# A decoder layer: the remainder pass of the attention scores over 64 rows in place of 128, and one copy of the keys' remainder in place of two

## What was changed

GpSimd writes the keys' remainder once, into the rows in which the rounded queries lie, and not into the other half. The remainder matmul of the scores contracts over these 64 rows alone: rows 0 to 63 for the first head of a pair, 64 to 127 for the second. The product of the two remainders is no longer computed. In steps of more than 512 keys both matmuls with `k_hi` now come ahead of both with `k_lo`.

```diff
@@ parts (GpSimd)
-                if what == "k":
-                    for h in range(2):
-                        i = pool.tensor_tensor(lo[h][own[h], at], new[own[h], :], hi[h][own[h], at].bitcast(F32), ALU.subtract)
-                    i.then_inc(k_lo_own, 1)
-                    pool.wait_ge(k_lo_own, nth)
+                into = own if what == "k" else other
                 for h in range(2):
-                    i = pool.tensor_tensor(lo[h][other[h], at], new[own[h], :], hi[h][own[h], at].bitcast(F32), ALU.subtract)
+                    i = pool.tensor_tensor(lo[h][into[h], at], new[own[h], :], hi[h][own[h], at].bitcast(F32), ALU.subtract)
                 i.then_inc(lo_ready, 1)
@@ scores (TensorE)
-                for n0 in range(0, n, 512):
-                    w = min(512, n - n0)
-                    last = n0 + w == n
-
-                    for r, k in enumerate((k_hi, k_lo)):
-                        pe.matmul(sc[:, at + n0:at + n0 + w], q_parts[b][h][:, i * P:(i + 1) * P], k[b][h][:, n0:n0 + w],
-                                  start=(r == 0), stop=(r == 1 and not last))
+                spans = [(n0, min(512, n - n0)) for n0 in range(0, n, 512)]
+                for n0, w in spans:
+                    pe.matmul(sc[:, at + n0:at + n0 + w], q_parts[b][h][:, i * P:(i + 1) * P], k_hi[b][h][:, n0:n0 + w],
+                              start=True, stop=False)
+                for n0, w in spans:
+                    pe.matmul(sc[:, at + n0:at + n0 + w], q_parts[b][h][half_rows[h], i * P:(i + 1) * P],
+                              k_lo[b][h][half_rows[h], n0:n0 + w], start=False, stop=n0 + w != n)
 
                 pe.matmul(sc[:, at + n - P:at + n], identb[:], causal[:], start=False, stop=True
                           ).then_inc(scores_done, 1)
```

More of the change, by code:

```diff
@@ L283, in decoder_layer @@
         w_hi_ready, w_lo_ready = sem("w_hi_ready"), sem("w_lo_ready")
-        parts_begun, k_hi_own, k_lo_own = sem("parts_begun"), sem("k_hi_own"), sem("k_lo_own")
+        parts_begun, k_hi_own = sem("parts_begun"), sem("k_hi_own")
         o_stored, x3_loaded, x_again = sem("o_stored"), sem("x3_loaded"), [sem("x_again_first"), sem("x_again_second")]
```

## The computation

```python
def _L0_attn_ref(x, Wq, Wk, Wv, bq, bk, bv, Wo, bo):
    q = jnp.einsum('bse,hed->bhsd', x, Wq) + bq[None, :, None, :]
    k = jnp.einsum('bse,hed->bhsd', x, Wk) + bk[None, :, None, :]
    v = jnp.einsum('bse,hed->bhsd', x, Wv) + bv[None, :, None, :]
    scores = jnp.einsum('bhsd,bhtd->bhst', q, k) / jnp.sqrt(jnp.float32(DH))
    causal = jnp.tril(jnp.ones((seq_len, seq_len), dtype=bool))
    scores = jnp.where(causal[None, None, :, :], scores, -jnp.inf)
    attn = jax.nn.softmax(scores, axis=-1)
    out = jnp.einsum('bhst,bhtd->bhsd', attn, v)
    out = out.transpose(0, 2, 1, 3).reshape(x.shape[0], seq_len, NUM_HEADS * DH)
    return out @ Wo + bo
```

## The kernel as it stood

| | us |
|---|---|
| kernel before, median of 3 runs | 1447.46 |
| the profiled execution | 1448.71 |
| span of the profiled execution | 1447.1 |
| TensorE matmuls busy (PE) | 1292.6 (89%) |
| VectorE busy (DVE) | 1047.4 (72%) |
| ScalarE busy (ACT) | 835.1 (58%) |
| GpSimd busy (POOL) | 517.9 (36%) |
| PE busy from 250 to 350 us | 91.75 |
| POOL busy from 250 to 350 us | 61.49 |

### Its profile

How to read it: one execution, slowest core, us unless ns; L and a number is a source line. 1 busy time by engine, 2 the same in 40 slices (tenths; PEclk the granted TensorE clock), 3 DMA queues, 4 the chain that set the end, 5 groups by cost and what they waited for, 6 DMA issues and landing times.

```text
span 1447.1 us, 28634 instructions
## 1 busy us (share of the span) xinstructions
PE 1292.6 (89%) x9118; PEld 1158.7 (80%) x9118; DVE 1047.4 (72%) x2183; ACT 835.1 (58%) x1877; POOL 517.9 (36%) x553
## 2 busy tenths in 40 slices
PE   4689999999999999998778998999778999999997
PEld 2478777877877878777657887887678999999997
DVE  5377676777777767777657777777564888888888
ACT  2377777777777777777524333334242666666651
POOL 4656675656666665654010000000044000000036
PEclk9799999999999999999979999999679999999999
DMA  6201001010101001010431111110054576766644
GB/s 205 73 1 41 31 15 40 29 40 24 31 29 40 15 29 40 30 30 16 121 92 38 42 41 42 41 41 7 15 197 164 188 219 218 225 221 220 223 142 144
DMA packets 120266, 122.97 MB, mean 85 GB/s; under 512 B 20482, under 2 KB 109078, under 8 KB 120086
## 3 DMA queue, kind: packets, MB, share of 16 engines
q1 hardware_dynamic: 116374, 111.81, 24.8%
q0 software_dynamic: 3840, 10.49, 2.3%
HBM read 93.31 MB, written 28.97 MB: 85 GB/s over the span
## 4 chain that ended last, share of the span: by engine, by line
PE 55%; POOL 15%; DVE 14%; issue 7%; ACT 6%; DMA 1%; SPq 0%; DVEq 0%; ACTq 0%; POOLq 0%
PE acc L1521 11%; PE sc L1507 11%; PE acc L1340 8%; POOL arena_r L626 6%; PE acc L1306 5%; PE tp L1367 4%; PE acc L1459 4%; POOL arena_r L622 3%; PE sc L1321 3%; ACT arena_r L1116 3%; DVE arena_r L762 3%; PE acc L1488 2%; POOL x_sorted L680 2%; POOL arena_r L611 2%; PE sc L1406 2%
## 5 line engine op out<-in xcount | busy, mean ns | idle before, releaser
L762 DVE TENSOR_TENSOR arena_r<-tp,arena_r 128x512 fp32r<-128x512 f32 (+3 forms) x384 | 202.0, 553 | 131.7 <-ACT arena_r L1116 125.7
L753 DVE TENSOR_REDUCE arena<-sc 128x1 f32<-128x128 f32 (+7 forms) x256 | 192.7, 753 | 51.6 <-PE sc L1324 48.2
L1108 ACT ACTIVATE arena<-sc,arena 128x128 f32<-128x128 f32 (+7 forms) x256 | 190.0, 742 | 47.0 <-DVE arena L753 46.9
L1367 PE MATMUL tp<-ident,arena 128*128 128x128 f32 x1152 | 179.4, 282 | 38.3 <-DVE arena_r L762 38.3
L1321 PE MATMUL sc<-arena_r 128*128 128x512 f32 (+3 forms) x768 | 194.8, 362 | 2.8 <-ACT arena L1108 2.6
L1222 ACT ACTIVATE arena<-sc,b1T 128x256 f32<-128x256 f32 x248 | 104.1, 471 | 156.4 <-PE sc L1507 143.2
L1521 PE MATMUL acc<-arena_r 128*128 128x256 f32 x1488 | 189.5, 288 | 5.3 <-DVE arena_r L995 5.3
L1116 ACT ACTIVATE arena_r<-tp 128x512 fp32r<-128x512 f32 (+3 forms) x384 | 176.3, 490 | 29.9 <-PE tp L1367 24.8
L1521 PEld LDWEIGHTS acc<-arena_r 128*128 128x128 f32 x1488 | 184.5, 196 | 5.5 <-issue 5.5
L1340 PE MATMUL acc<-arena_r 128*128 128x256 f32 (+1 forms) x1280 | 176.5, 285 | 4.8 <-DVE x_sb L771 4.8
L626 POOL TENSOR_TENSOR arena_r<-wo_sb,arena_r 64x512 fp32r<-64x512 f32 x128 | 164.3, 1283 | 8.8
(11 more groups left out here) (195 smaller groups left out, 2391.3 us busy)
## 6 DMA issues: line engine op xcount, KB each, us to landing
arena<-in_L_ffn_exp_w_dram SPq DMA_DIRECT2D x23, 1024.0 KB, 5.7
arena<-in_L_ffn_exp_w_dram SPq DMA_DIRECT2D x46, 512.0 KB, 3.8
x_sb<-row_inverses SPq DMA_DIRECT2D x32, 256.0 KB, 3.9
attention_out<-x_sb SPq DMA_DIRECT2D x16, 512.0 KB, 2.7
arena<-attention_out SPq DMA_DIRECT2D x16, 512.0 KB, 4.0
x_sorted<-zero_rows SPq DMA_DIRECT2D x46, 128.0 KB, 2.1
arena<-x_sorted SPq DMA_DIRECT2D x23, 256.0 KB, 3.5
y_sorted<-arena SPq DMA_DIRECT2D x23, 256.0 KB, 5.6
```

Source lines behind the costliest of these rows:

```text
L753: v.tensor_reduce(neg_max[:, s % 2:s % 2 + 1], sc[:, (s % 2) * 1024:(s % 2) * 1024 + n], AX.X, ALU.max, negate=True).then_inc(max_done, 1)
L762: v.tensor_tensor(probT_lo[h][:, t0:t0 + m, at], tp[k][:, 0:m * P].rearrange("p (a b) -> p a b", b=P), probT_hi[h][:, t0:t0 + m, at].bitca ...
L1108: act.activation(prob[s % 2][:, 0:n], sc[:, (s % 2) * 1024:(s % 2) * 1024 + n], ACT.Exp, bias=neg_max[:, s % 2:s % 2 + 1], accum_out=row_s ...
L1367: tr = pe.transpose(tp[k][:, r * P:(r + 1) * P], prob[h][:, (t0 + r) * P:(t0 + r + 1) * P], ident[:])
```

## Forecast, written ahead of the run

TensorE was taken to set the pace in attention, about 58 to 710 us. From 1447.5 us: + 46 for row-form changes, - 8 absorbed in waits, - 5 prologue, - 8 steady turns = 1472 us, range 1434 to 1498 us.

## Timing with the edit

Change in run time: +2.3%.

| | us |
|---|---|
| kernel before, median of 4 runs | 1446.84 (1442.86 to 1448.95) |
| changed kernel, median of 4 runs | 1479.56 (1477.09 to 1484.5) |
| ratio, with its 95% interval | 1.0234 [1.0199, 1.0269] |
| the profiled execution after | 1480.05 |
| its span | 1478.4 |

The account below looks back on a forecast made before the run.

Parts of the forecast that it names:

- Halving the rows saves TensorE nothing: Attention's score matmuls: their number and columns stay the same, so 64 rows in the remainder pass save TensorE no time.
- Each score step pays twice, on entering the narrow form and on leaving it: Attention's 256 score steps: TensorE seems to empty itself at each change between 128 and 64 rows, 512 changes.
- The size of it: 512 changes at 0.09 us, 46 us, of which 8 us fall into waits that exist: Score steps in attention: row-form changes add 46 us, some 8 us of it hidden in existing waits.
- The prologue gives back 5 us: Before the first scores: GpSimd drops subtractions of 2.6 us for each of two key halves, while ScalarE waits for it.
- The steady turns give back 8 us, out of 13 us in which ScalarE waited for GpSimd: Attention's steady turns: of ScalarE's 13.0 us of waits in 12 pieces, 8 us count as real time, TensorE being close behind.
- The strongest case for the other side: Attention: 64 rows leave matmul overlap unchanged, all GpSimd waits vanish, 5 + 13 = 18 us, 1429 us; faster by over 0.5%: 0.27.

## Afterwards

### Why the prediction was right

The changed kernel was forecast at 1472 us, slower, and took 1479.56 us, against 1446.84 us for the kernel before. The direction and the mechanism held; the size came out near because errors in it cancelled, and one term failed. The main cause of the loss is that TensorE hardly overlaps matmuls across a change between 128 and 64 rows, 512 times in the kernel: its 256 score steps took 69 us longer, of which 40 us reached the time. With TensorE's half of the change alone (the second score pass over 64 rows, both copies of the remainder still written) the kernel took 1488.23 us against 1446.16 us, 42 us more. With the same matmuls in an order that changes the row form 768 times in place of 512, it took 1525.46 us, and with the new order but 128 rows everywhere 1447.00 us.

Point by point:

- **Halving the rows saves TensorE nothing.** Right. A weight load took 184 ns with 64 rows and 192 ns with 128, and the 64-row score matmuls were no shorter than the 128-row ones (404 ns against 375 ns in the mean). For the weight load the Trainium skill says so in "TensorE: Matmul & The Clock Gate", section "LDWEIGHTS (loading the stationary operand)": the weight's columns set the time, not the contraction. The trace agrees.
- **Each score step pays twice, on entering the narrow form and on leaving it.** Right, and read before the change from transposes in the prologue, where one over 26 rows behind one over 128 rows started 0.38 us behind it and full ones followed each other every 0.22 us. After the change the weight load of the 64-row matmul started 0.07 us before the modelled end of the wide matmul, where before the loads of both passes ran ahead of their matmuls. The weight queue stood idle 61.7 us before these loads. The Trainium skill states this in "TensorEngine Tiling (Array Packing)", section "Tiling Modes", among the key properties: "Changing tiling mode (not just tile) drains the TensorE". The trace agrees, as 768 changes cost 46.6 us more than 512 with the same matmuls.
- **The size of it: 512 changes at 0.09 us, 46 us, of which 8 us fall into waits that exist.** The direction was right, and both terms were too small. The steps got 69 us longer in the trace, 0.13 us a change. The prologue of the kernel before had shown 0.16 us, and the prediction cut this to 0.09 us since weight loads were slow there and about half as long in attention. That was a misreading: the row below has four weight loads of the prologue in 0.72 us, 0.18 us each, as long as those of the scores. And not 8 but about 29 us were absorbed: with TensorE's half alone the steps got 70 us longer, and the stretch from the first to the last scores 40.5 us (650.6 to 691.1 us). TensorE's waits for VectorE before the transposes shrank from 38.3 to 19.0 us in the changed kernel, and its idle time in the whole stretch from 53.7 to 28.5 us. So the net of this term was 40 us where 46 - 8 = 38 was forecast: two errors that nearly cancel, which is luck.

```profile
15.23 0.72 PEld L1270 LDWEIGHTS sc<-ident,arena 128*128 128x128 f32 x4
```

- **The prologue gives back 5 us.** Right: the first scores began at 52.9 us in place of 58.0 us. GpSimd worked there without a pause and ScalarE waited for it, so each pair of subtractions taken away (2.6 us) came off the end.
- **The steady turns give back 8 us, out of 13 us in which ScalarE waited for GpSimd.** This step failed. With one copy alone, and 128 rows kept, those 13 us of waits vanished and the stretch of the scores got 3.5 us shorter; the kernel took 1441.87 us, 4.3 us less. TensorE's own waits before the transposes went only from 38.3 to 35.2 us, so ScalarE's waits mostly did not reach the engine that sets the pace. In the changed kernel even the 3.5 us are not to be had: with slower turns the waits vanish whether GpSimd writes one copy or two, and the stretch lasted 690.6 us with one and 691.1 us with two. The term was worth 0.5 us.
- **The rest.** The forecast had no term for what follows the last scores. It took 734.9 us in place of 738.5 us, with the same instructions, and 737.7 and 738.4 us with either half of the change alone. I ran nothing on this. The granted clock there reads 0.90 and 0.82 in the first two stretches of 30 us, against 0.85 and 0.81 before, so it may be the clock's; that is argued, not shown.

By the traces the sum is -5.1 + 40.0 - 3.6 = 31.3 us; the forecast had -5 + 38 - 8 = 25 us. The miss of 7.6 us in the time is about the size of the term for the steady turns.

The strongest case for the other side, that 64 rows change nothing in how matmuls overlap, would have given 1429 us. It failed twice: the overlap is lost, and of its 18 us for the waits for GpSimd the 5 us of the prologue came, while the 13 us of the steady turns were worth 3.5 us at best.

### What to carry to other kernels

Rows left out of one matmul in a stream of full ones bought nothing here and broke the stream: before such a change, count how often the row form alternates and take the price from a place in the trace where it already does, as it stands: 0.16 us there was nearer to the 0.13 us measured than 0.09 us was. Where the narrow form is wanted only to spare another engine work, zero the unused rows once and keep 128 rows; here that, with the product of the remainders left out all the same, took the kernel to 1441.87 us, where the 64-row form took it to 1479.56 us. A wait of an engine that does not set the pace is an upper bound: 13.0 us of ScalarE's waits for GpSimd were worth 3.5 us, and nothing once the turns were slower.

### What the runs showed of the hardware that was not expected

The price of a change is not one number. The two changes of a step cost 0.23 to 0.29 us together, at every length of the step. With wide and narrow matmuls alternating in the longer steps, two more changes in the middle of the step cost 0.40 us (medians of 1.35, 1.46, 1.58 and 1.69 us for 640, 768, 896 and 1024 keys, against 0.95, 1.07, 1.19 and 1.29 us). The starts within a step say where the time goes. In the steps of 1024 keys of the kernel before each matmul from the third on starts 0.23 to 0.24 us behind the one ahead. In the changed kernel the first narrow one, the second narrow one and the mask matmul each start 0.33 to 0.34 us behind the one ahead, so the narrow matmul right behind a change holds up the next one as well. In the alternating order every matmul from the second wide one on starts 0.42 to 0.43 us behind: 0.20 us of delay each in place of 0.10 us. Why a matmul behind a change holds up the next was not tried.

In the kernel with one copy and 128 rows, GpSimd's writing of zeros coincided with slower work of VectorE: the same scaling took up to 0.79 us beside it and 0.40 us after it. No run was made on this.
